# Sinkhorn rounds in four groups, with row products that move the matrix over a diagonal v

## The edit

There are now four groups instead of two halves, and their order in a round is fixed as C0 C1 C2 T0 T1 C3 T2 R0 R1 T3 R2 R3 on TensorE (C columns, T turn, R rows). The row product takes v, spread on a diagonal, as weights and moves four batches of KT, 128 columns, over it; its result lies along rows, so VectorE transposes it back before inverting. ScalarE does the column clamp, with a bias from `floor`. The clamp of u is folded into the multiplication as a minimum with 1/EPS. For group 0 GpSimd, not VectorE, makes the diagonal u. The kernel sums are folded into KT and `r_blk` beforehand. KT is laid out by plain batch number, so its loads, exponentials and scalings go in pieces of 256 columns. The column product itself is the same, with two steps of accumulation instead of four.

```diff
-HALVES = 2
-HG = G // HALVES
-HBT = B // HALVES
-TJ = 4
+GROUPS_S = 4
+TG = G // GROUPS_S
+TI = TG // BG
+BY_POOL = (0,)
...
+        u_pad = mem.sb("u_pad", [P, NG, BG, TI * WIDE])
+        v_pad = mem.sb("v_pad", [P, NG, BG, TI * WIDE])
+        den_v = mem.sb("den_v", [P, NG, D])
+        den_u = mem.sb("den_u", [P, NG, BG * 33])
+        inv_u = mem.sb("inv_u", [P, NG, TG])
+        held_u = mem.sb("held_u", [P, NG, TG])
...
+        ps_g = [mem.ps(f"ps_g{k}", [P, 512]) for k in range(NG)]
+        ps_v = [t[:, 0:D] for t in ps_g]
+        ps_u = [t[:, D:2 * D] for t in ps_g]
+        ps_t = [t[:, 2 * D:2 * D + BW].rearrange("p (c i q) -> p c i q", c=BG, q=BG) for t in ps_g]
...
+                for h in range(NG):
+                    sp.dma_start(Kv[:, h * TG:(h + 1) * TG, :], xv[:, h * TG:(h + 1) * TG, :]).then_inc(x_in[h], 16)
+                for h in range(NG):
+                    sp.dma_start(of_group(KT[:], h), of_group(io["x_t"], h)).then_inc(xt_in[h], 16)
...
+                c.step(g.memset(floor[:], -EPS))
+                c.step(g.affine_select(out=floor[:], in_=floor[:], compare_op=ALU.not_equal, fill=EPS, base=1 - P,
+                                       pattern=[[0, 1]], channel_multiplier=1))
...
+                with nc.gpsimd.Fori(0, NG * ITERS, NG) as i:
+                    pool.wait_ge(u_kept, i + NG)
+                    pool.wait_ge(s["u_read"], i + NG)
+                    g.tensor_tensor(u_diff[:], u_hist[:, bass.ds(i * TG + G, G)], u_hist[:, bass.ds(i * TG, G)],
+                                    ALU.subtract).then_inc(s["diffed"], NG)
+                    c = Chain(pool, s["held"], i)
+                    for h in range(NG):
+                        gs = slice(h * TG, (h + 1) * TG)
+                        pool.wait_ge(inv_done, i + h + 1)
+                        pool.sem_inc(s["seen"], 1)
+                        c.step(g.tensor_scalar(held_u[:, h, :], inv_u[:, h, :], 1.0 / EPS, 0.0, ALU.min, ALU.max))
+                        if h in BY_POOL:
+                            g.tensor_tensor(diagonal_u(h), held_u[:, h, :, None].broadcast_to([P, TG, BG]), r_blk[:, gs, :],
+                                            ALU.mult).then_inc(u_ready[h], NG)
+                        g.tensor_tensor(u_hist[:, bass.ds(i * TG + 2 * G + h * TG, TG)], held_u[:, h, :], r_t[:, gs],
+                                        ALU.mult).then_inc(u_kept, 1)
...
+                with nc.scalar.Fori(0, NG * ITERS, NG) as i:
+                    for h in range(NG):
+                        act.wait_ge(v_mm, i + h + 1)
+                        fn(den_v[:, h, :], ps_v[h], ACT.Relu, bias=floor[:]).then_inc(v_den, 1)
...
+                    act.wait_ge(v_ready, i + NG)
+                    nc.scalar.copy(v_hist[:, bass.ds(i * (B // NG) + B, B)].rearrange("p (h i q) -> p h i q", i=TI, q=BG),
+                                   v_pad[:].rearrange("p g c (i w) -> p (g c) i w", w=WIDE)[:, :, :, 0:BG]).then_inc(s["v_kept"], NG)
...
-                def to_rows(h, part):
-                    for g in range(part * HG // 2, (part + 1) * HG // 2):
-                        for q in range(BG):
-                            b = h * HBT + g * BG + q
-                            k = g * BG + q
-                            last = mm(rows_u[h][32 * q:32 * q + 32, g, :], KT[:, b * N:(b + 1) * N],
-                                      v_cur[:, h, k:k + 1].broadcast_to([P, WIDE]), start=True, stop=True)
-                    if part == 1:
-                        last.then_inc(u_mm[h], 1)
...
+                        last = mm(ps_g[h][32 * q:32 * q + 32, 2 * D:2 * D + BW], den_v[:, h, 32 * q:32 * q + 32],
+                                  pick[:].rearrange("p c j i -> p (c j i)"), start=True, stop=True)
+                    last.then_inc(t_mm, 1)
+
+                def to_rows(h):
+                    for i in range(TI):
+                        for c in range(BG):
+                            b = c * G + h * TG + i * BG
+                            last = mm(ps_u[h][32 * c:32 * c + 32, :], v_pad[:, h, c, 32 * i:32 * i + 32], KT[:, b * N:(b + BG) * N],
+                                      start=i == 0, stop=i == TI - 1)
+                    last.then_inc(u_mm, 1)
+
+                with nc.tensor.Fori(0, NG * ITERS, NG) as i:
                     pe.wait_ge(u_ready[0], i + 1)
-                    to_columns(0, range(TI))
+                    to_columns(0)
                     pe.wait_ge(u_ready[1], i + 1)
-                    to_columns(1, range(TI // 2))
-                    pe.wait_ge(v_den[0], i + 1)
+                    to_columns(1)
+                    pe.wait_ge(u_ready[2], i + 1)
+                    to_columns(2)
+                    pe.wait_ge(v_den, i + 1)
                     turn(0)
-                    to_columns(1, range(TI // 2, TI))
-                    pe.wait_ge(v_ready[0], i * 2 + 1)
+                    pe.wait_ge(v_den, i + 2)
+                    turn(1)
+                    pe.wait_ge(u_ready[3], i + 1)
+                    to_columns(3)
+                    pe.wait_ge(v_den, i + 3)
+                    turn(2)
+                    pe.wait_ge(v_ready, i + 1)
+                    pe.wait_ge(s["kt_scaled"], 1)
+                    to_rows(0)
+                    pe.wait_ge(v_ready, i + 2)
                     pe.wait_ge(s["kt_scaled"], 2)
-                    to_rows(0, 0)
-                    pe.wait_ge(v_den[1], i + 1)
-                    turn(1)
-                    pe.wait_ge(v_ready[0], i * 2 + 2)
-                    to_rows(0, 1)
-                    pe.wait_ge(v_ready[1], i * 2 + 1)
+                    to_rows(1)
+                    pe.wait_ge(v_den, i + 4)
+                    turn(3)
+                    pe.wait_ge(v_ready, i + 3)
+                    pe.wait_ge(s["kt_scaled"], 3)
+                    to_rows(2)
+                    pe.wait_ge(v_ready, i + 4)
                     pe.wait_ge(s["kt_scaled"], 4)
-                    to_rows(1, 0)
-                    pe.wait_ge(v_ready[1], i * 2 + 2)
-                    to_rows(1, 1)
+                    to_rows(3)
...
+                c.step(tt(r_blk[:], first_u[:, :, None].broadcast_to([P, G, BG]),
+                          own_batch[:, None, :].broadcast_to([P, G, BG]), ALU.mult))
...
-                def clamp(h, i):
-                    dve.wait_ge(v_mm[h], i + 1)
-                    v.tensor_scalar(den_v[:, h, :], ps_v[h][:, 0:D], EPS, None, ALU.max).then_inc(v_den[h], 1)
...
+                def scale_by_c(h):
+                    dve.wait_ge(s["kt_exp"], h + 1)
+                    here = of_group(KT[:], h).rearrange("p c (w n) -> p c w n", n=N)
+                    tt(here, here, of_group(c_t[:], h)[:, :, :, None].broadcast_to([P, BG, TG, N]), ALU.mult).then_inc(s["kt_scaled"], 1)
 
                 def invert(h, i):
-                    dve.wait_ge(t_mm[h], i + 1)
-                    dve.wait_ge(v_kept[h], i + 1)
-                    for part in range(2):
-                        bs = slice(part * HBT // 2, (part + 1) * HBT // 2)
-                        v.reciprocal(v_cur[:, h, bs], ps_t[h][:, bs]).then_inc(v_ready[h], 1)
+                    dve.wait_ge(t_mm, i + h + 1)
+                    dve.wait_ge(s["v_kept"], i + NG)
+                    v.reciprocal(diagonal_v(h), ps_t[h]).then_inc(v_ready, 1)
 
                 def rows(h, i, c):
-                    gs = slice(h * HG, (h + 1) * HG)
-                    dve.wait_ge(u_mm[h], i + 1)
-                    dve.wait_ge(u_kept[h], i + 1)
-                    c.step(tt(den_u[:, h, :], rows_u[h][:, :, 0], least[:, gs], ALU.max))
-                    v.reciprocal(inv_u[:, h, :], den_u[:, h, :]).then_inc(inv_done[h], 1)
-                    dve.wait_ge(inv_done[h], i + 1)
-                    tt(diagonal(h), inv_u[:, h, :].rearrange("p (j i) -> p j i", i=TI)[:, :, :, None].broadcast_to([P, TJ, TI, BG]),
-                       r_blk[:, gs, :].rearrange("p (j i) b -> p j i b", i=TI), ALU.mult).then_inc(u_ready[h], 1)
+                    dve.wait_ge(u_mm, i + h + 1)
+                    c.step(v.transpose(den_u[:, h, 0:D], ps_u[h]))
+                    dve.wait_ge(u_kept, i + h + 1)
+                    v.reciprocal(inv_u[:, h, :].rearrange("p (i q) -> p q i", q=BG),
+                                 den_u[:, h, :].rearrange("p (q w) -> p q w", w=33)[:, :, 0:TG]
+                                 .rearrange("p q (i a) -> p q i a", a=BG)[:, :, :, 0]).then_inc(inv_done, 1)
+                    if h not in BY_POOL:
+                        dve.wait_ge(inv_done, i + h + 1)
+                        v.scalar_tensor_tensor(out=diagonal_u(h), in0=inv_u[:, h, :, None].broadcast_to([P, TG, BG]), scalar=1.0 / EPS,
+                                               in1=r_blk[:, h * TG:(h + 1) * TG, :], op0=ALU.min, op1=ALU.mult).then_inc(u_ready[h], NG)
 
                 base = c.n
-                scale_by_c(0)
-                scale_by_c(1)
-                clamp(0, 0)
-                invert(0, 0)
```

(145 more changed lines are left out.)

70 lines of the change are left out of this document (18 added, 52 removed).

## The program it belongs to

```python
K = jnp.exp(-M / MU)
K = K / jnp.maximum(K.sum(axis=(-2, -1), keepdims=True), EPS)
u0 = r_
...
diff = jnp.sqrt(jnp.sum((u - u_prev) ** 2, axis=-1))
active = jnp.max(diff) > TOL
v_new = c_ / jnp.maximum(jnp.einsum('bnm,bnk->bmk', K, u), EPS)
u_new = r_ / jnp.maximum(jnp.einsum('bnm,bmk->bnk', K, v_new), EPS)
...
(u, _, v), _ = jax.lax.scan(step, (u0, u_prev0, v0), None, length=ITERS + 1)
P = u * K * jnp.swapaxes(v, -2, -1)
```

## The kernel as it stood

| what | value |
|---|---|
| median of 3 timed executions | 582.47 us |
| lowest, highest | 580.71, 583.54 us |
| span of the profiled execution (first to last instruction) | 577.6 us, mean granted clock 0.957 |
| Sinkhorn: first column product to the last round's end | about 16 to 180 us |
| busy: PE, PEld, DVE, ACT, POOL | 497.6, 405.7, 355.0, 283.1, 145.8 us |

### Profiler output for the unedited kernel

How to read it: one execution, slowest core, us unless ns; L and a number is a source line. 1 busy time by engine, 2 the same in 40 slices (tenths; PEclk the granted TensorE clock), 3 DMA queues, 4 the chain that set the end, 5 groups by cost and what they waited for, 6 DMA issues and landing times. The chain is left out here.

```text
span 577.6 us, 33734 instructions
## 1 busy us (share of the span) xinstructions
PE 497.6 (86%) x14446; PEld 405.7 (70%) x14446; DVE 355.0 (61%) x1202; ACT 283.1 (49%) x691; POOL 145.8 (25%) x254
## 2 busy tenths in 40 slices
PE   0699999999996999899999979679999960899994
PEld 0588888888885654566666659558888850799994
DVE  4755555555556766666666545757999985355552
ACT  4322222222221695355555453568887850677772
POOL 2111111111110000000000006632467665254553
PEclk9999999999998999999999997799999995799998
DMA  8060000000000017594320002000011122343430
GB/s 268 31 237 0 0 0 0 0 0 0 0 0 2 0 28 152 114 352 72 95 75 18 1 1 79 1 3 2 0 59 39 60 71 88 83 121 98 112 102 19
DMA packets 22653, 34.36 MB, mean 59 GB/s; under 512 B 3616, under 2 KB 15909, under 8 KB 22216
## 3 DMA queue, kind: packets, MB, share of 16 engines
q1 hardware_dynamic: 19824, 27.23, 17.3%
q0 software_dynamic: 2784, 6.56, 3.2%
HBM read 25.98 MB, written 8.26 MB: 59 GB/s over the span
## 5 line engine op out<-in xcount | busy, mean ns | idle before, releaser
L231 PEld LDWEIGHTS ps_u<-v_cur,buf_b 128*32 128x32 f32 x7936 | 77.7, 109 | 12.3 <-DVE v_cur L300 9.7
L231 PE MATMUL ps_u<-v_cur,buf_b 128*32 128x32 f32 x7936 | 81.7, 198 | 3.8 <-DVE buf_b L289 2.4
L215 PE MATMUL ps_v<-buf_a,u_pad 128*32 128x128 f32 x1984 | 67.5, 278 | 7.7 <-issue 6.4
L215 PEld LDWEIGHTS ps_v<-buf_a,u_pad 128*32 128x32 f32 x1984 | 52.3, 111 | 11.2 <-issue 9.6
L300 DVE RECIPROCAL v_cur<-ps_vt 128x32 f32<-128x32 f32 x124 | 35.3, 326 | 32.4 <-PE ps_vt L222 32.4
L593 PE MATMUL ps_h<-buf_c,up 128*128 128x512 f32 x96 | 50.7, 625 | 0.4 <-DVE buf_c L809 0.2
L1727 POOL DMA_INDIRECT out<-yb,token_i x39 | 38.3, 983 | 47.8 <-DVE resid L1829 46.7
L179 POOL TENSOR_TENSOR u_hist<-inv_u,r_sum 128x16 f32 x62 | 13.7, 221 | 131.0 <-DVE inv_u L307 131.0
L1750 PE MATMUL m_h<-xT,w_near 128*128 128x128 f32 x312 | 42.4, 280 | 0.0
L195 ACT ACTIVATE over<-u_diff 128x32 f32<-128x32 f32 x31 | 7.1, 229 | 71.6 <-POOL u_diff L175 71.6
L985 POOL MEMSET eps<- 128x1 f32 x1 | 0.1, 98 | 166.4 <-POOLq L526 166.4
(11 more groups left out here) (307 smaller groups left out, 1116.9 us busy)
## 6 DMA issues: line engine op xcount, KB each, us to landing
cw_b<-cw_d SPq DMA_DIRECT2D x16, 512.0 KB, 7.8
xt<-sorted_x SPq DMA_DIRECT2D x39, 136.0 KB, 2.2
w<-in_w SPq DMA_DIRECT2D x2, 2048.0 KB, 16.4
buf_a<-in_x SPq DMA_DIRECT2D x4, 512.0 KB, 6.5
buf_b<-in_x_t SPq DMA_DIRECT2D x4, 512.0 KB, 6.8
buf_d<-in_x_nt SPq DMA_DIRECT2D x1, 2048.0 KB, 10.1
sorted_x<-nobody SPq DMA_DIRECT2D x1, 1088.0 KB, 4.6
out<-yb,token_i POOLq DMA_INDIRECT x39, 2.3
```

The lines of the kernel that those rows point to most:

```text
L215: last = mm(ps_v[h][32 * j:32 * j + 32, 0:D], u_pad[:, h, j, 32 * i4:32 * i4 + 32], K[:, g * D:(g + 1) * D], start=i4 == 0, stop=i4 == TI - 1)
L231: last = mm(rows_u[h][32 * q:32 * q + 32, g, :], KT[:, b * N:(b + 1) * N], v_cur[:, h, k:k + 1].broadcast_to([P, WIDE]), start=True, stop= ...
```

## A guess before measuring

TensorE (4.3 us), VectorE (4.2 us) and a chain joining them (4.55 us) were to bound a round of 4.65 us, 0.47 less. Over 31 rounds that is 14.6 us: 582.5 - 14.6 gives 568 us, range 558 to 578.

## On the chip

Run time went down by 2.9%.

The changed kernel takes 564.62 us (median of 4 executions, 563.96 to 566.73), against 581.83 us (580.71 to 583.54) for the kernel before, run beside it. The ratio is 0.9706, 95% interval 0.9675 to 0.9736: 17.2 us faster.

The account below looks back on a forecast made before the run.

Parts of the forecast that it names:

- main term: Row product on TensorE in each Sinkhorn round: loads were to fall from 2.50 to about 1.67 us.
- the round's closing leg: End of the round's chain: after VectorE's inversion, column product 3, turn 2 and row product 0 again, about 1.25 us.
- Row loads from 2.50 to about 1.67 us: TensorE's row product, each round: 64 instructions of 128 columns instead of 256 of 32, all gained on TensorE's path.
- Turns 0.65 to 0.70 us: TensorE's turns in each round: they double in number, from 0.35 us to 0.65 to 0.70 us.
- 0.30 us for the restart of TensorE's loop: TensorE, each round: loop restart counted as 0.30 us of its 4.3 us of work.
- VectorE 4.2 us a round, transposes at 0.27 us: VectorE, each round: inversions 1.2 us and row steps 3.0 us, with four PSUM transposes at 0.27 us each.
- The chain that sets the round: Row product 0, four row steps and one inversion on VectorE, column product 3, turn 2, row product 0: 4.55 us.
- two nearly full engines: TensorE at 4.3 us and VectorE at 4.2 us: the round was therefore taken as 4.65 us.
- First round and later stages within 1 us: First round and the stages behind the rounds: they should change by at most about 1 us.
- The way to a slower kernel: VectorE: transposes of 0.5 us or more, slow diagonal writes; round 5.3 us, kernel 588 us; slower by over 0.5%: 0.08.
- The sum: All 31 rounds: 0.47 us less each, 14.6 us in all, from 582.5 to 568 us.

## Looking back

### Why the prediction was right, and where its chain was not

The forecast was 568 us (558 to 578) and faster; measured were 564.6 us, ratio 0.9706. Its direction and main term held, its account of the round's closing leg did not. In the comparisons named below the kernel before took 580.0 to 580.1 us.

**The main cause** is the form of the row product. Moving four batches of KT, 128 columns, over a diagonal v takes 64 weight loads a round, 1.57 us, where 256 loads for 32-column products took 2.50 us. With this form alone put back to the narrow one, and all else of the change kept, the kernel took 585.3 us and the round was 5.12 us, as before the change. With the wide form alone in the old halves it took 572.6 us, round 4.86. So the wide form gives 0.26 us a round by itself and 0.52 with the groups and the helpers, and these give nothing without it. (The 5.3 us by which the kernel with the narrow form is behind the kernel before are mostly its first two rounds, 4.4 us longer; the later ones are equal.)

**Row loads from 2.50 to about 1.67 us.** Right; it was 1.57. The Trainium skill, TensorEngine Tiling (Array Packing), Instruction Overhead, says that a matmul has about 60 cycles of overhead, so that one of few columns takes as long as one of 60; at 2.4 GHz that is 25 ns. The trace agrees in direction: instructions of 32 columns come every 15.0/1536 = 9.8 ns, those of 128 columns every 9.4/384 = 24.5 ns, so four times the columns cost 2.5 times the time (granted clock 1.00 in both). The figure itself can't be compared, as these are spacings with four column tiles of the array at work, not the latency of one instruction.

**Turns 0.65 to 0.70 us.** Too small: their loads are busy 5.4/6 = 0.90 us a round. In the timelines eight loads took 0.16 us before and 0.23 us after. It didn't show in the round, as TensorE isn't what sets it.

**0.30 us for the restart of TensorE's loop.** It was counted in TensorE's sum, and shows in the kernel before and in the narrow one. In the changed kernel column product 0 starts 0.15 to 0.19 us behind row product 3, the longer ones put down to GpSimd's u, so at most that much is left of it.

**VectorE 4.2 us a round, transposes at 0.27 us.** Nearly right. The transpose is 0.298 us; the reciprocal (0.206) and the write (0.193) are as forecast, and so are the four inversions (1.22 us together), with a gap of 0.10 us and not 0.04 ahead of the write, and VectorE's stretch from inversion 0 to its last write is 136.72 - 132.48 = 4.24 us, a wait of 0.26 us in it included.

**The chain that sets the round.** The forecast had it right that row product 0 (of the first of the four groups), four row steps and one inversion on VectorE make most of it, but closed it over column product 3 (of the last group) and turn 2, to 4.55 us. In the timeline what closes it is VectorE's pause at the start of its loop (0.36 us) and inversion 0 (0.36 us); the leg over TensorE ends 0.11 us earlier and would close the lap at 4.49 us. The forecast counted a restart of the loop for TensorE and none for VectorE. Two measurements bear on this. With 16 of TensorE's 64 column instructions a round left out the round stayed at 4.60 us. With one operation of 0.19 us and its gap given back to VectorE it became 4.84 us and the kernel took 572.5 us. So TensorE's work is not the limit any more, and VectorE's order is. Which of the two legs closes it is read from the 0.11 us alone: neither run shortened one of them. The allowance in the forecast for "two nearly full engines" (to 4.65 us) fell near 4.60 without naming the pause, and that is luck.

**Why 0.93 us off TensorE gave 0.52 us.** The doubled turns took 0.55 us of it back: over six rounds TensorE's loads together are busy 25.53/6 = 4.26 us a round before and 22.89/6 = 3.82 after, 0.44 us less. TensorE sits idle 0.79 us a round, nearly as long as before (0.87), but what it now waits on is VectorE's order, which took its place as the limit. ScalarE's clamps are what keeps VectorE short enough: with them back on VectorE, in the one order that was tried (three of the four ahead of the inversions), the round was 5.35 us and the kernel took 590.4 us, slower than before the change.

**First round and later stages within 1 us.** Right for both: the first column product starts 0.2 us later, the first round is 0.9 us shorter, and what follows the matmul that sums the convergence flags behind the rounds is 0.7 us longer. Not in the sum was the end of the last round: from its first column product to that matmul it is 7.44 us, not 6.19, and VectorE's last row step ends 1.8 us behind TensorE's last loads there, not 0.9.

**The way to a slower kernel** (transposes of 0.5 us or more) was not taken, as they took 0.298 us. It named the right engine: VectorE is where such a change turns slower, as the clamps showed.

**The sum.** 14.6 us were forecast from 0.47 us a round. The rounds gave 0.52 us each and 14.9 us in the profile, up to the matmul that sums the convergence flags. The medians differ by 17.2 us; against the 580.0 us of the kernel before in the later comparisons it would be 15.4 us, so the rest is of the size by which that kernel's own medians differ.

### What to carry to other kernels

When many small products share the shape of their result, put the vectors on a diagonal as weights and move the matrices: fewer and wider instructions cut TensorE's time here from 2.50 to 1.57 us, though only a quarter of each row that comes out is kept. Count at once what the new layout costs the engine that reads the result; a part that gains nothing alone (the groups, a clamp on ScalarE) can be worth half of the change or all of it with the other part in place. To find what sets a loop, follow one engine in its order from an event to the same event a lap later, and test it from both sides: work taken off an engine that isn't the limit comes back as waiting, and work added to the one that is lengthens the lap by what doesn't fit into its idle time (here 0.24 us for an operation of 0.19 us with its gap, and 0.75 us for four clamps of about 1.2 us).

### What the hardware showed that was not expected

- VectorE pauses 0.35 to 0.36 us where its loop starts again with an inversion, as TensorE does for 0.30 us. The profile puts the pause down to the matmul that the next operation also waits for; it stayed the same when that matmul came 0.13 us earlier. With the column clamps back on VectorE its loop starts with a clamp, and the pause there was 0.27 us, though the clamp's input had been complete for 0.3 us. That it is the restart is an inference from where it stands, and why it is shorter before a clamp isn't shown.
- TensorE's restart of 0.30 us, plain where TensorE is never kept waiting, showed as at most 0.15 to 0.19 us where its last product had waited 0.34 us for VectorE.
- With the narrow products in four groups TensorE stalled for 2.0 and 2.5 us in the first pass through its loop, waiting for nothing that the profile shows. Behind the stalls the granted clock was 0.50 from 28 to 32 us, the level of 1.2 GHz, and the loads of three column products took 2.34 us, against 1.25 us at a granted clock of 1.00. That kernel took 5.3 us more than the kernel before at an equal round. A transfer on the profile's queue for instructions lies just ahead of each stall, at 20.9 and 24.5 us, but the kernel before has two as well, at 21.1 and 25.2 us, and no stall follows its second. What the stalls are stays open.
